# Expert stage of a token-routed layer: order of the weight-split pieces and of the row gathers

### Which function is being tuned?

```python
idx = jnp.argsort(-score, axis=0)[:cap].T          # 32 experts x 321 tokens
xe = xf[idx]
up = jnp.einsum('eci,eji->ecj', xe, w_up)          # 256 -> 2 x 512
gate, upv = jnp.split(up, 2, axis=-1)
hact = jax.nn.silu(gate) * upv
ye = jnp.einsum('ecj,eoj->eco', hact, w_down)      # 512 -> 256
out = out.at[idx.reshape(-1)].add((w[..., None] * ye).reshape(-1, C))
```

### Which lines change?

On ScalarE the third and fourth pieces of the next expert's up weights are copied ahead of the gates of the third and fourth chunk instead of behind them. On VectorE the first down piece and the third and fourth up pieces get their low halves sooner: the down piece ahead of the third chunk's product, the third up piece ahead of the subtraction of the transposed rows, the fourth ahead of the fourth chunk's product. On GpSimd the rows of three experts are asked for before the loop, and inside it those of expert m + 3 instead of m + 2, ahead of the output of expert m; the waits inside the gather are as they were.

```diff
@@ scalar, body @@
                 split_down(n, r, 0)
+                split_up(n + 1, 1 - r, 2)
                 if there(n):
                     gate(n, r, 2)
-                split_up(n + 1, 1 - r, 2)
                 weigh(n - 1, 1 - r, 1)
                 turned_hi(n + 1, 1 - r)
+                split_up(n + 1, 1 - r, 3)
                 if there(n):
                     gate(n, r, 3)
-                split_up(n + 1, 1 - r, 3)
                 weigh(n - 1, 1 - r, 2)
@@ vector, body @@
                 up_lo(n + 1, 1 - r, 1)
+                down_lo(n, r, 0)
                 hidden(n, r, 2)
-                down_lo(n, r, 0)
                 hidden_lo(n, r, 2)
+                up_lo(n + 1, 1 - r, 2)
                 turned_lo(n + 1, 1 - r)
+                up_lo(n + 1, 1 - r, 3)
                 hidden(n, r, 3)
-                up_lo(n + 1, 1 - r, 2)
                 hidden_lo(n, r, 3)
                 if there(n + 1):
                     row_weight(n + 1, 1 - r)
-                up_lo(n + 1, 1 - r, 3)
                 down_lo(n, r, 1)
@@ gpsimd @@
             gather(0)
             gather(1)
+            gather(2)
             for m in range(NE):
-                gather(m + 2)
+                gather(m + 3)
                 wait(pool, added, 16 * ST * m)
```

### What did one profiled run look like?

How to read it: one execution, slowest core, us unless ns; L and a number is a source line. 1 busy time by engine, 2 the same in 40 slices (tenths; PEclk the granted TensorE clock), 3 DMA queues, 4 the chain that set the end, 5 groups by cost and what they waited for, 6 DMA issues and landing times. The chain is left out here.

```text
span 1398.7 us, 33022 instructions
## 1 busy us (share of the span) xinstructions
PE 1218.6 (87%) x12021; PEld 1028.3 (74%) x12021; DVE 1161.0 (83%) x3004; ACT 881.7 (63%) x1544; POOL 489.7 (35%) x494
## 2 busy tenths in 40 slices
PE   4699999999999999999852434699999999999996
PEld 2477777777777777777532333699999999999996
DVE  5689999999999999998788789677777877777773
ACT  1478888888888888888832543455555555555552
POOL 1023333333333333333212000344545554455443
PEclk9799999999999999999965556899999999999998
DMA  9444455445445554541404100455665566556642
GB/s 249 112 126 119 124 142 136 116 132 143 136 115 133 139 136 114 138 116 36 152 18 96 1 0 0 142 157 154 179 190 155 154 189 180 157 154 193 174 117 26
DMA packets 128330, 176.57 MB, mean 126 GB/s; under 512 B 19962, under 2 KB 116620, under 8 KB 124108
## 3 DMA queue, kind: packets, MB, share of 16 engines
q1 hardware_dynamic: 110796, 153.67, 36.7%
q0 software_dynamic: 17408, 21.25, 9.5%
HBM read 133.72 MB, written 41.15 MB: 125 GB/s over the span
## 5 line engine op out<-in xcount | busy, mean ns | idle before, releaser
L866 ACT ACTIVATE at<-ps_s 128x1024 f32<-128x1024 f32 x256 | 249.5, 1035 | 20.0 <-PE ps_s L570 19.9
L2461 POOL DMA_INDIRECT out_rows<-ye,slot_token x96 | 151.2, 1575 | 230.2 <-ACT ye L2306 212.2
L252 PE MATMUL ps_s<-xet,whi 128*128 128x322 f32 x640 | 206.3, 322 | 11.1 <-DVE wlo L2376 9.6
L254 PE MATMUL ps_s<-xet,whi 128*128 128x322 f32 x640 | 199.4, 312 | 0.0
L253 PE MATMUL ps_s<-xet,wlo 128*128 128x322 f32 x640 | 198.9, 311 | 0.0
L2275 ACT ACTIVATE sg<-ps_s 128x322 f32<-128x322 f32 x160 | 70.5, 440 | 172.8 <-PE ps_s L254 172.8
L2376 DVE TENSOR_TENSOR wlo<-raw,whi 128x640 fp32r<-128x640 f32 x192 | 153.9, 817 | 2.3 <-ACT whi L2285 1.3
L2359 DVE TENSOR_TENSOR hm<-ps_s,sg 128x322 f32<-128x322 f32 x128 | 63.3, 494 | 99.6 <-ACT sg L2275 97.6
L252 PEld LDWEIGHTS ps_s<-xet,whi 128*128 128x128 f32 x640 | 121.7, 190 | 19.3 <-issue 15.8
L252 PE MATMUL psx<-whi,hs 128*128 128x256 f32 (+1 forms) x480 | 134.5, 280 | 0.6 <-issue 0.3
L253 PE MATMUL psx<-whi,hs 128*128 128x256 f32 (+1 forms) x480 | 134.5, 280 | 0.0
(11 more groups left out here) (391 smaller groups left out, 3368.4 us busy)
## 6 DMA issues: line engine op xcount, KB each, us to landing
raw<-in_wexp SPq DMA_DIRECT2D x32, 1280.0 KB, 6.5
halo<-gray_dram SPq DMA_DIRECT2D x96, 288.0 KB
xb<-in_x SPq DMA_DIRECT2D x64, 384.0 KB, 4.6
raw<-in_wexp SPq DMA_DIRECT2D x32, 640.0 KB, 8.1
gray_dram<-g SPq DMA_DIRECT2D x32, 256.0 KB, 3.3
out_rows<-h SPq DMA_DIRECT2D x64, 128.0 KB, 1.8
token_rows<-xf SPq DMA_DIRECT2D x64, 128.0 KB, 2.4
pre_dram<-pre SPq DMA_DIRECT2D x30, 128.0 KB, 6.7
```

The source lines that it names most:

```text
L252: nc.tensor.matmul(o, lh, rh, start=first, stop=False)
L254: return nc.tensor.matmul(o, lh, rl, start=False, stop=last)
L866: nc.scalar.activation(at[:, t, 2 * i:2 * i + 2, :, 0:R].rearrange("p j k q -> p (j k) q"), ps_s[i][:, :, :, :].rearrange("p j k q -> p (j ...
L2461: nc.gpsimd.indirect_dma_start(out=out, out_offset=bass.IndirectOffsetOnAxis(ap=slot_token[0:w, 3 * m + st:3 * m + st + 1], axis=0), in_=y ...
```

### How fast was the old version?

| | |
|---|---|
| median of three runs | 1399.3 us (1398.76 to 1401.44) |
| the profiled execution, its own time | 1400.5 us |
| its span, first to last instruction | 1398.7 us |
| TensorE matmul busy | 1218.6 us, 87% |
| VectorE busy | 1161.0 us, 83% |
| ScalarE busy | 881.7 us, 63% |
| GpSimd busy | 489.7 us, 35% |
| mean granted TensorE clock | 0.932 |
| 850 to 1385 us: matmul / VectorE / ScalarE / GpSimd busy | 498.4 / 408.4 / 270.5 / 250.1 of 535 us |

### Faster or slower?

New time over old: 0.9835, so faster.

The changed kernel takes 1377.02 us (median of four, 1376.25 to 1377.65) against 1399.39 us for the kernel before, measured beside it: ratio 0.9835, 95% interval 0.9822 to 0.9848, so 22.4 us less. Its span in the trace is 1375.9 us against 1398.7.

The account below looks back on a forecast made before the run. TensorE was taken to set the pace in the 32 expert bodies. Savings of 14.7 to 17.7 us on low-half waits and most of 3.2 us on row waits summed to 15 to 20 us: 1382 us, range 1376 to 1391.

Parts of the forecast that it names:

- the seam: Between two expert bodies on TensorE: waits for low halves of up weights, 0.49 to 0.59 us per body, 14.7 to 17.7 saved.
- the forecast sum: Over the expert bodies: the savings at the border of two experts and on gathered rows, together 15 to 20 us.
- The rows: TensorE's six waits beyond the first for gathered rows: earlier gathers on GpSimd remove most of 3.2 us.
- The rival that the forecast named: Inserted pieces wait on each other, gates and products slip, each body loses 0.3 us more: 1409 us; chance of slower 0.04.
- the two holes of VectorE and ScalarE: Idle 1.12 us on VectorE, 1.25 us on ScalarE before the gate; to take a 0.81 us low half, 0.73 us copy.

### Why was the prediction right, and which terms it sized too small?

**The main cause.** Before, in every body TensorE stood still at the seam, ahead of the next expert's first up matmul, until VectorE had made the low half of the fourth piece of that expert's up weights. Counted by the start times of its matmuls this took 17.9 us over 30 bodies, and 0.5 us after the change. With only that piece put back behind the row weights the changed kernel went from 1377.0 to 1392.5 us; with only that piece moved ahead of them, beside the earlier gathers, the kernel before went from 1400.1 to 1377.7 us. Both runs show that the end of this one piece sets the wait at the seam; the other moves in the order are not needed for it. The rest of the gain is 6.1 us that TensorE had lost waiting for gathered rows ahead of the transposes.

**The range and the direction** held: faster, 1382 us forecast with 1376 to 1391, measured 1377.0. The time lies only 1 us inside the lower end, and the gain of 22.4 us lies beyond the 15 to 20 us of the forecast sum; the reason is in its terms.

**The seam, forecast at 14.7 to 17.7 us,** measured 17.4. That it costs almost twice the listed wait (9.6 us) was right, and so was the way to it, from the spacing of starts. The listed wait per body was 0.32 us, the time won back 0.58 us.

**The rows, forecast at most of 3.2 us,** were mis-sized: 6.1 us were lost there, and the earlier gathers alone, in the old order, took off 5.8 us (1394.4 against 1400.1). The step that failed was to take the listed idle time as the price of these waits, although at the seam it had just been seen to be too little. Six waits were listed, but in 17 of 30 bodies the first up matmul behind the transposes came later than the 0.65 us of an undisturbed one.

**What removes the waits for rows** was put down to the earlier gathers alone. They do remove them, but so does the new order by itself: with the gathers as before it took 1376.2 us, no more than the whole change. The forecast did not follow what an earlier last piece sets free. The load of the next 1280 KB of weights waits for that piece, and so it started 3.94 us instead of 0.45 us ahead of the gathers, and the 640 KB load asked for next went from 0.46 us behind the first gather to 0.43 us ahead of it; the rows then landed in 4.1 instead of 6.2 us. With the large load held back to its old place beside the gathers, and the small one slipping back with it, the landing was 6.1 us and the time 1395.2 us; with the gathers one expert sooner, the held loads cost nothing (1375.8 us). So the waits for rows had two remedies in this change, either one enough, and their gains don't add: 17.4 us at the seams are there with both, 6.1 us at the transposes come from whichever is present.

**The rival that the forecast named,** inserted pieces that hold up gates and products so that each body loses 0.3 us more, did not come about. In the changed kernel ScalarE still stood idle for 0.64 us before the fourth chunk's gate and VectorE for 0.26 us before its product, so nothing that was moved ahead held these up, the waits listed for TensorE in the experts' stage name no gate and no product, and the piece ended 3.1 us ahead of need. But the danger on the other side was real in a form that the forecast didn't name: with the seam removed and the rows left both late in their request and slow in landing, 20.8 us were lost at the transposes instead of 6.1, and the kernel gained only 4.6 us.

**Why the piece was late** the forecast didn't say either. It read the two holes of VectorE and ScalarE as room to move work into, which was right, but the old place was worse than merely late in a queue. The row weights ahead of the piece (L2383) wait for ScalarE to scale the last down tile of the expert before (L2306). In the kernel before this wait is not listed, because VectorE's queue reached the row weights just as the scaling ended, at 1039.07 us:

```profile
1038.60 0.47 ACT L2306 ACTIVATE ye<-psx,weight 66x256 f32<-66x256 f32 x1 [0.69 <-PE psx L254]
...
1039.22 0.23 DVE L2383 SCALAR_TENSOR_TENSOR is<-xe,cst 128x3 f32<-128x3 f32 x1
```

In the changed kernel with the fourth low piece put back, where less work stands ahead of the row weights, VectorE idled 0.53 us at that wait, and the seam was the same 17.9 us. Taking work out ahead of that wait did nothing; moving the piece past it did everything.

**What stays open.** Why the rows take 6 us beside a fresh load and 4 us behind an older one was shown as an effect of when the loads start, not taken apart further. Which of the two loads matters is not separated: where the rows took 4 us the 640 KB started 0.43 us ahead of them, where they took 6 us behind the first gather. The kernel before with the one line moved and the earlier gathers lies between: the 1280 KB started 1.88 us ahead and the 640 KB 0.11 us behind, and the last of the three gathers landed 7.3 us after the first was issued (medians), against 8.5 us before and 6.4 us in the changed kernel. There the lead of the large load is what differs most from the kernel before, so it counts with the small one still behind; what the small one adds is open. In both kernels the transfer engines are nearly full as the gathers run. Here are the first 4 us behind the load and gathers before, and the 4 us behind the gathers in the changed kernel (the last two columns are the DMA share and GB/s):

```profile
1041.00:1045.00 4.00, 4.00 (x30) 4.00 (x29) 2.82 (x7) 1.52 (x4) 3.18 (x3) 1.00 0.92 255
```

```profile
1049.50:1053.50 4.00, 4.00 (x32) 4.00 (x31) 3.20 (x8) 2.13 (x4) 3.37 (x3) 1.00 0.95 311
```

By queue, in the same windows (packets, MB, share of the 16 engines), first before, then changed; q1 holds SyncE's loads, q0 GpSimd's indirect transfers:

```profile
q1 hardware_dynamic: 93, 0.95, 63.5%
q0 software_dynamic: 112, 0.07, 28.1%
```

```profile
q1 hardware_dynamic: 187, 1.08, 75.3%
q0 software_dynamic: 131, 0.16, 20.1%
```

The two queues' shares add up to the 0.92 and 0.95, so in these windows loads and indirect transfers divide the time of the same 16 engines. The Trainium skill, DMA: Bandwidth & Descriptors, section "Issuing engines are not separate DMA queues", says that transfers started by different engines end up on the same 16 DMA engines and interleave there; the shares by queue agree with that, though no run here took the weight load away altogether.

### What carries over to other kernels?

Price a TensorE wait by the spacing of matmul starts across it, not by the idle time that is listed: here the listed 12.8 us stood for 24.0 us lost, and holes under about 0.16 us were not listed at all. When a piece of work gates the pacing engine, look for the wait that stands ahead of it in its queue, above all one that leads back to the pacing engine itself, and move the piece past it. Before a wait is removed, ask what the next tight thing is, and what the freed buffer will start: with the weight loads in their old place and the rows asked for late, removing the same seam was worth 4.6 us instead of 22.

### What did the runs show that I had not expected?

- Two parts of a change, 5.8 us alone and 23.9 us alone, were worth 22.4 us together.
- Holding a 1280 KB load back by some 3.5 us, and with it a 640 KB load by 0.5 to 0.9 us, cost 19 us (1376.2 against 1395.2) with rows asked for two experts ahead, and nothing (1377.0 against 1375.8) with three.
- Of all the moves in the order of two engines, a single line on VectorE beside the earlier gathers gave the whole gain: 1377.7 us.
